# Sandwich layer on eight cores: the last column group of the last pass goes tile by tile, and its tiles are finished in quarters

**Profile.** One profiled execution on the slowest core, in us unless ns is written; L12 is line 12 of the kernel. 1 busy time (PEld: TensorE's weight loads), 2 busy tenths in 40 slices (PEclk: granted clock), 3 DMA queues, 4 the chain that ended last, 5 costly groups with the idle time before them and its releaser, 6 DMA issues.

```text
span 2006.9 us, 27773 instructions; the slowest of 8 cores (1989.2 to 2006.9 us)
## 1 busy us (share of the span) xinstructions
PE 1918.8 (96%) x10592; PEld 1027.3 (51%) x10592; DVE 699.8 (35%) x1038; ACT 299.9 (15%) x335; POOL 428.2 (21%) x714
## 2 busy tenths in 40 slices
PE   3699999999999999999999999999999999999996
PEld 2588754444444444444444444444444444488852
DVE  5668233343541222344452122232231122231133
ACT  3443100221111000132111000032011000021101
POOL 5245310231321100133222100023121110032200
PEclk9799999999999999999999999999999999999998
DMA  7879976886577442699568543296467544199854
GB/s 203 291 272 324 397 281 217 268 224 189 186 259 256 153 149 87 230 277 230 167 201 301 183 167 145 87 326 182 139 205 258 184 162 167 60 375 392 282 224 164
DMA packets 149648, 444.89 MB, mean 222 GB/s; under 512 B 72592, under 2 KB 72592, under 8 KB 129424
## 3 DMA queue, kind: packets, MB, share of 16 engines
q0 software_dynamic: 74880, 342.39, 49.8%
q1 hardware_dynamic: 74640, 100.73, 17.7%
HBM read 225.76 MB, written 33.55 MB: 129 GB/s over the span
## 4 chain that ended last, share of the span: by engine, by line
PE 86%; DMA 8%; DVE 3%; issue 2%; ACT 1%; POOL 0%; DVEq 0%; SPq 0%; ACTq 0%; POOLq 0%
PE ps L1083 30%; PE ps L1041 27%; PE ps L1053 26%; DMA arena<-wg 6%; DMA arena<-u 1%; PE ps L925 1%; DVE arena L1177 1%; PE ps L955 1%; PE ps L957 1%; PE ps L904 1%; DVE arena L1260 0%; DVE arena L1303 0%; DVE arena L1284 0%; DVE arena L1191 0%; ACT arena L760 0%
## 5 line engine op out<-in xcount | busy, mean ns | idle before, releaser
L1041 PE MATMUL ps<-arena 128*128 128x512 bf16 (+1 forms) x3520 | 648.6, 338 | 17.6 <-DMA arena<-wg 16.4
L1053 PE MATMUL ps<-arena 128*128 128x512 bf16 (+1 forms) x3520 | 646.5, 337 | 3.3 <-ACT arena L876 1.5
L1083 PE MATMUL ps<-arena 128*128 128x512 bf16 x2816 | 608.6, 379 | 0.0
L1041 PEld LDWEIGHTS ps<-arena 128*128 128x128 bf16 x3520 | 344.3, 98 | 289.0 <-issue 25.8
L1053 PEld LDWEIGHTS ps<-arena 128*128 128x128 bf16 x3520 | 344.0, 98 | 270.7 <-issue 6.1
L1083 PEld LDWEIGHTS ps<-arena 128*128 128x128 bf16 x2816 | 275.5, 98 | 331.8
L1355 DVE SCALAR_TENSOR_TENSOR arena<-ps,arena 128x512 bf16<-128x512 f32 (+1 forms) x220 | 141.5, 643 | 717.3 <-PE ps L1053 715.1
L876 ACT ACTIVATE arena<-ps,arena 128x512 bf16<-128x512 f32 (+1 forms) x220 | 132.3, 601 | 1515.7 <-PE ps L1041 1512.3
L614 POOL DMA_DIRECT2D arena<-wg x220 | 124.3, 565 | 616.1 <-PE ps L1041 524.5
L1364 DVE TENSOR_SCALAR arena<-arena 128x5632 bf16<-128x5632 bf16 x76 | 123.8, 1629 | 318.9 <-DMA arena<-wd 318.6
L619 POOL DMA_DIRECT2D arena<-wu x220 | 124.4, 565 | 466.3 <-PE ps L1053 457.1
(11 more groups left out here) (115 smaller groups left out, 497.6 us busy)
## 6 DMA issues: line engine op xcount, KB each, us to landing
arena<-wg POOLq DMA_DIRECT2D x220, 512.0 KB, 5.1
arena<-wu POOLq DMA_DIRECT2D x220, 512.0 KB, 4.7
arena<-wd POOLq DMA_DIRECT2D x76, 1408.0 KB, 6.0
arena<-uprev SPq DMA_DIRECT2D x16, 1024.0 KB, 9.7
arena<-u SPq DMA_DIRECT2D x16, 1024.0 KB, 13.7
x1sp<-arena SPq DMA_DIRECT2D x16, 1024.0 KB, 4.8
arena<-x1sp SPq DMA_DIRECT2D x16, 1024.0 KB, 9.4
out<-arena SPq DMA_DIRECT2D x16, 1024.0 KB, 6.8
```

The costliest lines, as they stand in the source:

```text
L1041: mm = t.matmul(ffn_bank(p, 2 * hb)[:, 0:n_tok], wgb[b][:, kt * 128:(kt + 1) * 128], xnt[p % 2][:, kt * n_tok:(kt + 1) * n_tok], start=(kt ...
L1053: mm = t.matmul(ffn_bank(p, 2 * hb + 1)[:, 0:n_tok], wub[b][:, kt * 128:(kt + 1) * 128], xnt[p % 2][:, kt * n_tok:(kt + 1) * n_tok], start ...
L1083: mm = t.matmul(s2_bank_ap(p, dg, ti), Hbuf[:, hb * n_tok + ti * 128: hb * n_tok + (ti + 1) * 128], wdp[r][:, o * 512:(o + 1) * 512], star ...
```

**Timings so far.**

| | before |
|---|---|
| median of 3 runs | 2009.49 us (2008.14 to 2010.57) |
| profiled execution, its own time | 2008.68 us |
| its span (slowest core, core 1) | 2006.9 us |
| spans of the eight cores | 1989.2 to 2006.9 us |
| PE busy | 1918.8 us (96%) |
| DVE busy | 699.8 us (35%) |
| ACT busy | 299.9 us (15%) |
| L1083 matmuls (down projection) | 2816, 608.6 us |

**Computes.**

```python
def _qlinear(x, wq, scale):
    W = (wq.astype(jnp.float32) - ZERO_POINT) * scale[:, None]
    return jnp.einsum('bsd,hd->bsh', x, W)
def _L0_ffn_ref(x, ...):                       # DIM 2048, HID 5632
    gate = jax.nn.silu(_qlinear(x, wq_gate, s_gate))
    up = _qlinear(x, wq_up, s_up)
    return _qlinear(gate * up, wq_down, s_down)

x = x + _layernorm(_L0_attn_ref(_layernorm(x), ...))
x = x + _layernorm(_L0_ffn_ref(_layernorm(x), ...))
```

**Change tried.** In the last column group of the last pass TensorE goes through all 44 hidden blocks for tile 0 and then through all 44 for tile 1. VectorE and ScalarE treat the two tiles one after the other: moments, square root, reciprocal and bias for one tile alone, then application, addition and store in four quarters of 512 columns. The order of VectorE's conversions of the weights, and the loads of the weights, are as before.

```diff
...
@@ -458,14 +461,17 @@
                 q_.wait_ge(res_out[1], 16 * (OT[p] // 2))
             x1_load(p, 0)
             x1_load(p, 1)
-        for ti in range(NO[NP - 1]):
-            store(NP - 1, ti)
-            if ti + 2 < NO[NP - 1]:
-                go = OT[NP - 1] + ti
-                q_.wait_ge(res_out[ti % 2], 16 * (go // 2 + 1))
-                x1_load(NP - 1, ti + 2)
-        q_.wait_ge(res_out[0], 16 * 8)
-        q_.wait_ge(res_out[1], 16 * 8)
+
+        for ti in range(2):
+            go = OT[NP - 1] + ti
+            for c in range(4):
+                q_.wait_ge(z_res, 4 * ti + c + 1)
+                q_.dma_start(out_hbm[go * 128:(go + 1) * 128,
+                                     512 * c:512 * c + 512],
+                             x1t[ti][:, 512 * c:512 * c + 512]).then_inc(
+                                 res_out[ti], 16)
+        q_.wait_ge(res_out[0], 16 * (7 + 4))
+        q_.wait_ge(res_out[1], 16 * (7 + 4))
         for b in range(4):
             q_.wait_ge(x1_out[b], 16 * scnt[b])
 
...
@@ -831,12 +837,16 @@
                     if s == bk[k] + 8:
                         evac_x(q, k)
 
-        def l4_root(p):
-            s_.wait_ge(l4_mv, OT[p] + NO[p])
-            s_.activation(sd4[:, 0:NO[p]],
-                          mv4.rearrange("p (t c) -> p t c", c=2)[
-                              :, 0:NO[p], 1],
-                          AF.Sqrt, bias=c_eps).then_inc(l4_sd, 1)
+        def last_root(ti):
+            s_.wait_ge(l4_mv, OT[NP - 1] + ti + 1)
+            s_.activation(sd4[:, ti:ti + 1], mv4[:, 2 * ti + 1:2 * ti + 2],
+                          AF.Sqrt, bias=c_eps).then_inc(z_sd, 1)
+
+        def last_apply(ti, c):
+            s_.wait_ge(z_bi, ti + 1)
+            yc = y4(NP - 1, ti)[:, 512 * c:512 * c + 512]
+            s_.activation(yc, yc, AF.Identity, scale=rs4[:, ti:ti + 1],
+                          bias=bi4[:, ti:ti + 1]).then_inc(z_app, 1)
 
         def l4_apply(p, ti):
             s_.wait_ge(l4_bi, p + 1)
...
@@ -882,9 +892,10 @@
                             l4_apply(p - 1, ti)
                 if p + 1 < NP:
                     step(p + 1, hb - OFF[p], True)
-        l4_root(NP - 1)
-        for ti in range(NO[NP - 1]):
-            l4_apply(NP - 1, ti)
+        for ti in range(2):
+            last_root(ti)
+            for c in range(4):
+                last_apply(ti, c)
 
 
     def emit_tensor(t):
...
@@ -1059,7 +1070,7 @@
                 if p + 1 < NP:
                     insert(p + 1, hb - OFF[p], 1)
             nt = NO[p]
-            for dg in range(4):
+            for dg in range(4 if p + 1 < NP else 3):
                 for hb in range(HB):
                     r, o = hb // 11, hb % 11
                     if o == 0:
...
@@ -1089,6 +1100,21 @@
                             mm.then_inc(s2_done, 1)
                         elif o == 10 and ti == nt - 1:
                             mm.then_inc(s2_piece, 1)
+
+        p = NP - 1
+        t.wait_ge(e_st, s2n(p, 1, 1))
+        for ti in range(2):
+            for hb in range(HB):
+                r, o = hb // 11, hb % 11
+                if o == 0:
+                    t.wait_ge(wdz, 4 * (wdn(p, 3) - 1) + r + 1)
+                mm = t.matmul(s2_bank_ap(p, 3, ti),
+                              Hbuf[:, hb * PASS[p] + ti * 128:
+                                   hb * PASS[p] + (ti + 1) * 128],
+                              wdp[r][:, o * 512:(o + 1) * 512],
+                              start=(hb == 0), stop=(hb == HB - 1))
+                if hb == HB - 1:
+                    mm.then_inc(s2_done, 1)
 
 
     def emit_vector(v):
...
@@ -1392,9 +1418,6 @@
         def l4_norm(p):
             n = NO[p]
             mean = mv4.rearrange("p (t c) -> p t c", c=2)[:, 0:n, 0]
-            if p == NP - 1:
-                v.wait_ge(l4_sd, 1)
-                v.reciprocal(rs4[:, 0:n], sd4[:, 0:n]).then_inc(l4_rs, 1)
             v.wait_ge(l4_rs, p + 1)
             v.scalar_tensor_tensor(nm4[:, 0:n], mean, -1.0, rs4[:, 0:n],
                                    ALU.mult, ALU.mult).then_inc(l4_nm, 1)
...
@@ -1402,6 +1425,34 @@
             v.tensor_tensor(bi4[:, 0:n], nm4[:, 0:n],
                             shift[:, OT[p]:OT[p] + n],
                             ALU.add).then_inc(l4_bi, 1)
+
+        def last_moments(ti):
+            p = NP - 1
+            v.wait_ge(e_st, s2n(p, 3, ti))
+            v.wait_ge(l4_app, OT[p])
+            v.bn_aggr(mv4[:, 2 * ti:2 * ti + 2],
+                      st4[:, ti * 24:(ti + 1) * 24]).then_inc(l4_mv, 1)
+
+        def last_norm(ti):
+            one = slice(ti, ti + 1)
+            v.wait_ge(z_sd, ti + 1)
+            v.reciprocal(rs4[:, one], sd4[:, one]).then_inc(z_rs, 1)
+            v.wait_ge(z_rs, ti + 1)
+            v.scalar_tensor_tensor(nm4[:, one], mv4[:, 2 * ti:2 * ti + 1],
+                                   -1.0, rs4[:, one], ALU.mult,
+                                   ALU.mult).then_inc(z_nm, 1)
+            v.wait_ge(z_nm, ti + 1)
+            go = OT[NP - 1] + ti
+            v.tensor_tensor(bi4[:, one], nm4[:, one], shift[:, go:go + 1],
+                            ALU.add).then_inc(z_bi, 1)
+
+        def last_result(ti, c):
+            go = OT[NP - 1] + ti
+            v.wait_ge(z_app, 4 * ti + c + 1)
+            v.wait_ge(x1_in[ti], 16 * (go // 2 + 1))
+            xc = x1t[ti][:, 512 * c:512 * c + 512]
+            v.tensor_tensor(xc, y4(NP - 1, ti)[:, 512 * c:512 * c + 512],
+                            xc, ALU.add).then_inc(z_res, 1)
 
         def result(p, ti):
             go = OT[p] + ti
...
@@ -1466,10 +1517,13 @@
                         zero_point(p, dg + 1, r)
                 for ti in range(NO[p]):
                     down_evac(p, dg, ti)
-            l4_moments(p)
-        l4_norm(NP - 1)
-        for ti in range(NO[NP - 1]):
-            result(NP - 1, ti)
+                    if p == NP - 1 and dg == 3:
+                        last_moments(ti)
+                        last_norm(ti)
+                        for c in range(4):
+                            last_result(ti, c)
+            if p + 1 < NP:
+                l4_moments(p)
 
     with nc.Block() as block:
         @block.sync
```

More of the change, by code:

```diff
@@ L260, in build_program @@
                                           sem("e_st"))
-    l4_mv, l4_sd, l4_rs, l4_nm, l4_bi, l4_app, res_ok = (
-        sem("l4_mv"), sem("l4_sd"), sem("l4_rs"), sem("l4_nm"),
+    z_sd, z_rs, z_nm, z_bi, z_app, z_res = (
+        sem("z_sd"), sem("z_rs"), sem("z_nm"), sem("z_bi"), sem("z_app"),
+        sem("z_res"))
+    l4_mv, l4_rs, l4_nm, l4_bi, l4_app, res_ok = (
+        sem("l4_mv"), sem("l4_rs"), sem("l4_nm"),
         sem("l4_bi"), sem("l4_app"), sem("res_ok"))
```

**After the run.** About level: a run takes 0.32% less time than it did.

The kernel became faster by 0.3%: 2003.29 us in place of 2010.57 us (medians of seven runs each; the 2009.49 us further up is that of the first three), ratio 0.9968 with a 95% interval of 0.9956 to 0.9980. By the ratio that is about 6.4 us less, between 4.0 and 8.8. The predicted gain was 5.5 us. In some executions of any of these kernels the cores of one die (cores 0 to 3 or 4 to 7), or of both, show a lower granted clock and take longer; the ratios leave these executions out, and where one was profiled only the other die is read.

A forecast was written before the change was run, and what follows sets the result against it. TensorE was taken to bound the kernel up to its last matmul, with a 17.5 us tail behind it. A tail 8.0 us shorter less 2.5 us of TensorE waiting gave 5.5 us saved: 2004.0 us, range 2001.5 to 2006.5.

The forecast's parts named there:

- The tail: Behind the last matmul on the slowest core, to the span's end: 9.5 us instead of 17.5, 8.0 saved.
- The start of tile 1's application: In the tail after the change: some 3.1 us behind tile 1's last matmul.
- The last store: At the end of the tail: about 2.9 us from its addition's end for a quarter of the bytes, 4.75 before.
- the quarter: In tile 1's finish: an estimated 0.57 us per application and 0.6 to 0.7 per addition, the last ending near 6.6.
- to give 2.5 us back: Last column group: TensorE, on tile 0 alone, waits for the weights until 1980.0, 2.5 us in all.
- The reason named: Last group's weights: tile 0 reaches the pieces twice as early, while neither loads nor conversions move.
- The feared cases: Slowest core: fourth piece some 4 us later, or small stores queueing as long; gain 1 or 2 us, 2008 us.

**Why the prediction was right.**

**The main cause.** The kernel is faster because tile 0's finish, 8.3 us from evacuation to last addition, left the end of the kernel and lies under tile 1's matmuls, and because the last tile is applied, added and stored in quarters. From tile 1's evacuation to the end of the span it was 16.1 us before and 10.0 after on the slowest cores. The stage, counted from the issue of the last piece of weights and averaged over the cores, took 35.86 us before and 30.61 after. With TensorE's order alone put back the time was that of before (ratio 1.0004, 0.9992 to 1.0016) and the stage was 36.56 us: tile 1 stands in VectorE's queue behind tile 0. With whole-tile application, addition and store put back instead the stage was 32.84 us. So the order, with the quarters and the finish by tile there, is worth about 6 us, the quarters, with the order there, 2.2, and the order with the finish by tile, but without the quarters, 3.0. How much quarters would give with neither the order nor the finish by tile was not measured; an estimate from the rows is 1.9 us.

**The tail was forecast 8.0 us shorter; it was 7.5.** Behind tile 0's evacuation 17.5 us were left before, and behind tile 1's 10.0 after, not 9.5. The start of tile 1's application was right (3.2 us behind the evacuation for 3.1): tile 0 takes the table load, 1.28 us on ScalarE, out of the path, and the trace has no load for tile 1. The Trainium skill, "ScalarE: Activation LUTs", section "What ACT_TABLE_LOAD costs", gives about 1283 ns for the load and a further 1380 ns of draining for each switch of tables. The trace agrees with the first and does not show the second: the load ends at 1985.29 and the square root starts at 1985.30. The last store was right too: 3.0 us from the last addition to the end, for a forecast 2.9, and 4.4 us with whole-tile stores. The Trainium skill, "DMA: Bandwidth & Descriptors", section "Anatomy of one DMA — SWDGE (gpsimd) path", has about 2.0 us of fixed cost and 436 GB/s for a DMA that GpSimd issues; an estimate by it is 4.4 us for a 1024 KB store and 2.6 for 256 KB, 1.8 apart. The stores here are issued by SP, and their rows are 1.4 apart. The term that was mis-sized is the quarter: four applications of 512 columns take 2.93 us, 0.73 each and not 0.57, the first addition starts 0.98 us behind the first application, and the additions follow each other every 0.71 us. So the last one ends 7.0 us behind the evacuation, not 6.6.

**TensorE was forecast to give 2.5 us back, by waiting for the third and fourth piece of the last group's weights.** On the slowest core after the change tile 1's evacuation came 20.85 us after the issue of the last piece; before, tile 0's, the first of the tail, came at 18.34. That is 2.5 us, and 2.3 on the mean of the eight cores. The wait was the mechanism, but that the number came out to the tenth is in part luck: the two waits on that core are 0.19 and 1.77 us, 2.0 in all, 0.4 us of the difference because the third piece's conversion began 2.6 us behind the issue of the fourth and not 3.0 as in the row of before. What makes up the rest was not in the forecast: three stretches of matmuls together are 0.3 us longer than one of 88 (4.91 + 2.53 + 12.03 for 19.16), and 0.2 is the one matmul by which tile 0 was ahead of tile 1 before. That it is a wait was shown by taking it away: with the first piece used for both tiles in turn, the 88 matmuls ran without a gap in 19.2 us and ended 2.3 us sooner after the issue. The reason named, weights that come no earlier than before, was the larger part of it: when VectorE took the fourth piece ahead of the third group's evacuations, the stretch up to tile 1's evacuation fell by only 0.7 us, and TensorE still waited about 1 us for a load that on its slowest core landed 5.9 us after its issue. That load can't be issued sooner with these four buffers: it goes into the one that the third group's last piece leaves.

**The sum.** 5.5 us were forecast; the stage shows 5.2, and the ratio of the times about 6.4 with 4.0 to 8.8 in the interval, so the two agree within the noise. That the forecast time, 2004.0 us, lies only 0.7 us from the measured median says less than it seems: the runs after the change that went into the ratio reach from 2002.0 to 2006.1 us. The feared cases, a fourth piece that lands some 4 us later or small stores that queue for as long, did not come: VectorE did not have to wait for the fourth piece on the slowest core, and there the small stores landed in 2.3 to 2.6 us each.

**What to carry to other kernels.**

Where a kernel's end is a chain of one-tile work after a stage that ends for all tiles at once, let the stage end tile by tile and pipeline the last tile in pieces. Here the order alone gave 3.0 of the 5.2 us. A finish by tile needs a stage that ends by tile: with both tiles ending together it put tile 1 8.2 us behind tile 0 on VectorE, and nothing was gained. Going tile by tile halves the time in which a group of weights is used for the first time, so price the last pieces' landing and conversion: here waiting for them took back almost a third of the gain (2.3 of 7.5 us). Keep as much work on the last tile as the previous tile's finish needs (8.3 us here): with 33 matmuls, 7.1 us, left for it, that finish itself became a wait of 1.2 us.

**What was not expected of the hardware.**

The wait did not lower TensorE's clock. Three stretches of core 0 after the change, the whole group, the waits and the matmuls behind them; after the busy times of PE, its weight loads, DVE, ACT and POOL come the granted clock, the DMA share and GB/s:

```profile
1969.90:1991.50 21.60, 19.43 (x88) 8.36 (x87) 10.63 (x16) 4.51 (x6) 0.54 (x1) 1.00 0.35 130
1975.00:1979.30 4.30, 2.53 (x11) 1.00 (x11) 4.01 (x5) 0.00 (x0) 0.00 (x0) 1.00 0.16 63
1979.30:1991.50 12.20, 11.93 (x53) 5.32 (x55) 4.90 (x10) 4.51 (x6) 0.00 (x0) 1.00 0.20 73
```

The granted clock was 1.00 (2.4 GHz) in all three, with 1.77 us of waiting in the second.

In five of the 32 core records of the four kernels with quarters the stretch from the last evacuation to the end took 10.6 to 11.2 us and not 9.7 to 10.0. On two of the five the additions were on time and the end came 3.7 and 4.2 us after the last of them, not 3.0; the slowest of the eight stores landed 3.1 and 3.6 us after its issue, where on the slowest core after the change it was 2.6. So it is a late store that ended the span. Why is open.
